# Self-attention scores: one matmul per head on 64 rows of the array instead of one per pair of heads with block-diagonal keys

## The diff under test

The keys are kept without zeros, [128, NP, S]. Each head's scores are a matmul of its own over 64 rows; even heads go to one bank, odd heads to another. The bank for that is the one that held the cross-attention outputs; these now share a bank with the self-attention outputs, with waits between the two users. The keys are copied out of PSUM in one copy of 128 partitions instead of two of 64.

```diff
-        qT, kT = buf("qT", [128, NP, S]), buf("kT", [128, NP, 2, S])
+        qT, kT = buf("qT", [128, NP, S]), buf("kT", [128, NP, S])
...
-        sc_b, csc_b, pt_b, cpt_b, pv_b, cpv_b = banks[0:6]
+        sc_b, csc_b, pt_b, cpt_b, pv_b, odd_b = banks[0:6]
+        cpv_b = pv_b
...
                         for j in range(2):
                             p = 2 * g + j
-                            last = nc.tensor.matmul(sc_b[:, j * 2 * S:(j + 1) * 2 * S], qT[:, p, :], kT[:, p, :, :],
-                                                    start=True, stop=True)
+                            for half, bank in enumerate((sc_b, odd_b)):
+                                rows = slice(half * D, (half + 1) * D)
+                                last = nc.tensor.matmul(bank[:, j * S:(j + 1) * S], qT[rows, p, :], kT[rows, p, :],
+                                                        start=True, stop=True)
...
                         need(oT_ready[(g - 1) % NG], sa_now if g else sa_now - 1)
+                        if g == 0:
+
+                            need(coT_ready[NG - 1], ca_now - 1)
+                        if g == 0 and run_ff:
+                            need(ff.tnT_ready, ff_now)
...
                             need(ff.tnT_ready, ff_now)
+                        if g == 0 and run_sa:
+
+                            need(oT_ready[NG - 1], sa_now)
                         need(coT_ready[(g - 1) % NG], ca_now if g else ca_now - 1)
...
-                def take_key(i, half):
-
+                def take_key(i):
 
                     need(k_done[i], qkv_now)
                     need(sc_done[2 * i + 1], qkv_now - 1)
-                    rows = slice(half * D, (half + 1) * D)
-                    copy(kT[rows, 4 * i:4 * i + 4, half, :], pj[i][rows, :].rearrange("p (c k) -> p c k", c=4)).then_inc(k_ready[i][half], 1)
+                    copy(kT[:, 4 * i:4 * i + 4, :], pj[i][:, :].rearrange("p (c k) -> p c k", c=4)).then_inc(k_ready[i], 1)
...
                     def sa_mask_(g):
-                        mask(g, sa_now, sc_done, sc_b, sa_mask_now, sa_mask_set, masked, least, exp_done, masked_done, S)
+                        places = [(sc_b, odd_b)[j % 2][:, j // 2 * S:(j // 2 + 1) * S] for j in range(GH)]
+                        mask(g, sa_now, sc_done, places, sa_mask_now, sa_mask_set, masked, least, exp_done, masked_done, S)
```

More of the change, by code:

```diff
@@ L777, in decoder @@
             [sem(f"sa_{k}{i}") for i in range(2)] for k in ("q_done", "k_done", "v_done", "q_ready", "v_ready"))
-        k_ready = [[sem(f"sa_k_ready{i}_{half}") for half in range(2)] for i in range(2)]
+        k_ready = [sem(f"sa_k_ready{i}") for i in range(2)]
         cq_done, cq_high_ready, cq_ready = (
@@ L793, in decoder @@
              ("up", (hid_ready,), -1),
-             ("key", (k_ready[0][0], k_ready[0][1]), 2),
+             ("key", (k_ready[0],), 2),
              ("sa_project", (sa_out,), 1),
@@ L801, in decoder @@
              ("query", (q_ready[1],), 2),
-             ("key", (k_ready[1][0], k_ready[1][1]), 2),
+             ("key", (k_ready[1],), 2),
              ("value", (v_ready[1],), 2)),
@@ L993, in sa_scores @@
                         need(q_ready[g // 2], sa_now)
-                        need(k_ready[g // 2][0], sa_now)
-                        need(k_ready[g // 2][1], sa_now)
+                        need(k_ready[g // 2], sa_now)
                         need(masked_done[(g - 1) % NG], sa_now if g else sa_now - 1)
@@ L1299, in _ @@
                 nc.gpsimd.memset(mhalf[:, :], -0.5).then_inc(zeros_done, 1)
-                nc.gpsimd.memset(kT[:, :, :, :], 0.0).then_inc(zeros_done, 1)
-                pool.wait_ge(zeros_done, 2)
+                pool.wait_ge(zeros_done, 1)
                 pool.sem_inc(const_done, 1)
@@ L1436, in centre, with mask @@
                                                 ALU.subtract, ALU.mult).then_inc(st.z_done, 1)
-                    def mask(g, now, done, bank, mask, mask_set, masked, least, exps, ready, w):
+                    def mask(g, now, done, places, mask, mask_set, masked, least, exps, ready, w):
                         held(done[g], now)
@@ L1445, in mask @@
                             h = g * GH + j
-                            last = nc.vector.tensor_tensor_reduce(out=masked[g % 2][:, j, :], in0=bank[:, j * w:(j + 1) * w], in1=mask[:, :],
+                            last = nc.vector.tensor_tensor_reduce(out=masked[g % 2][:, j, :], in0=places[j], in1=mask[:, :],
                                                                   scale=1.0, scalar=3e38, op0=ALU.add, op1=ALU.min,
@@ L1451, in sa_mask_ @@
                     def sa_mask_(g):
-                        mask(g, sa_now, sc_done, sc_b, sa_mask_now, sa_mask_set, masked, least, exp_done, masked_done, S)
+                        places = [(sc_b, odd_b)[j % 2][:, j // 2 * S:(j // 2 + 1) * S] for j in range(GH)]
+                        mask(g, sa_now, sc_done, places, sa_mask_now, sa_mask_set, masked, least, exp_done, masked_done, S)
                     def ca_mask_(g):
-                        mask(g, ca_now, csc_done, csc_b, ca_mask_now, ca_mask_set, c_masked, c_least, cexp_done, cmasked_done, SC)
+                        places = [csc_b[:, j * SC:(j + 1) * SC] for j in range(GH)]
+                        mask(g, ca_now, csc_done, places, ca_mask_now, ca_mask_set, c_masked, c_least, cexp_done, cmasked_done, SC)
                     def ca_query_low(i):
@@ L1535, in body @@
                     if run_qkv:
-                        take_key(0, 0)
-                        take_key(0, 1)
+                        take_key(0)
                     if run_ca:
@@ L1546, in body @@
                     if run_qkv:
-                        take_key(1, 1)
-                        take_key(1, 0)
+                        take_key(1)
                     if run_sa:
```

## What the kernel has to compute

```python
def _mha(s, t, kv_w, q_w, o_w, o_b, mask):
    k, v = jnp.split(s @ kv_w, 2, axis=-1)
    q = t @ q_w
    k, v, q = (_heads(k), _heads(v), _heads(q))          # H=16, D=64
    scores = jnp.einsum('bhqd,bhkd->bhqk', q, k) * D ** (-0.5)
    scores = jnp.where(mask[:, None] == 0, jnp.float32(-1000000000.0), scores)
    attn = jax.nn.softmax(scores, axis=-1)
    o = jnp.einsum('bhqk,bhkd->bhqd', attn, v)
    ...
    return o @ o_w + o_b

tn = _ln(t, norm_g, norm_b)
t = _mha(tn, tn, skv, sq, sow, sob, tgt_mask) + t        # self-attention
tn = _ln(t, norm_g, norm_b)
t = _mha(src, tn, ckv, cq, cow, cob, src_mask) + t       # cross-attention
tn = _ln(t, pg, pb)
t = t + (jax.nn.relu(tn @ w1 + b1) @ w2 + b2)            # feed-forward
```

## The kernel as it stood

| | before |
|---|---|
| time, median of 3 runs | 2938.94 us (2931.0 to 2942.95) |
| the profiled execution: span | 2934.2 us (it is one execution of those timed or like them) |
| TensorE matmuls (PE) busy | 2868.0 us (98%) |
| TensorE weight loads (PEld) busy | 2345.2 us (80%) |
| VectorE (DVE) busy | 2021.9 us (69%) |
| ScalarE (ACT) busy | 2124.2 us (72%) |
| GpSimd (POOL) busy | 1326.2 us (45%) |

### One profiled run, no edit

One profiled execution on the slowest core, in us unless ns is written; L12 is line 12 of the kernel. 1 busy time (PEld: TensorE's weight loads), 2 busy tenths in 40 slices (PEclk: granted clock), 3 DMA queues, 4 the chain that ended last, 5 costly groups with the idle time before them and its releaser, 6 DMA issues. The chain is left out here.

```text
span 2934.2 us, 77376 instructions
## 1 busy us (share of the span) xinstructions
PE 2868.0 (98%) x22096; PEld 2345.2 (80%) x22096; DVE 2021.9 (69%) x9789; ACT 2124.2 (72%) x8121; POOL 1326.2 (45%) x2155
## 2 busy tenths in 40 slices
PE   7699999999999999999999999999999999999997
PEld 5578888888888888888888888888888888888876
DVE  4476767767676777767677776767777676767764
ACT  2377777777777777777777777777777777777773
POOL 2344444444444444444444444444444444444441
PEclk9899999999999999999999999999999999999997
DMA  6400000100000010000000000010000010000000
GB/s 151 108 2 0 0 0 0 37 16 0 0 0 0 21 31 0 0 0 0 21 31 0 0 0 0 0 42 11 0 0 0 0 37 16 0 0 0 0 0 15
DMA packets 55345, 39.60 MB, mean 13 GB/s; under 512 B 20140, under 2 KB 49940, under 8 KB 55316
## 3 DMA queue, kind: packets, MB, share of 16 engines
q1 hardware_dynamic: 55236, 38.75, 4.7%
q10 hardware_dynamic: 80, 0.49, 0.1%
HBM read 31.89 MB, written 1.05 MB: 11 GB/s over the span
## 5 line engine op out<-in xcount | busy, mean ns | idle before, releaser
L1329 POOL TENSOR_TENSOR L_c_probs<-L_c_probs,L_c_part 128x480 f32<-128x480 f32 x384 | 378.9, 987 | 590.3 <-DVE L_c_part L1466 590.3
L1238 ACT ACTIVATE L_probs<-L_masked,L_least 128x128 f32<-128x128 f32 x1536 | 597.8, 390 | 58.0 <-DVE L_least L1446 49.5
L1238 ACT ACTIVATE L_c_probs<-L_c_masked,L_c_least 128x120 f32<-128x120 f32 x1536 | 583.1, 385 | 3.2 <-DVE L_c_least L1446 3.1
L1329 POOL TENSOR_TENSOR L_probs<-L_probs,L_part 128x512 f32<-128x512 f32 x384 | 399.1, 1039 | 291.7 <-DVE L_part L1466 291.7
L999 PE MATMUL bank<-L_kT,L_qT 128*128 128x256 f32 x1536 | 413.0, 391 | 3.9 <-DVE L_least L1446 3.8
L1446 DVE CUSTOM_DVE_ANT_0 L_masked<-bank,L_sa_mask_now 128x128 f32<-128x128 f32 x1536 | 352.0, 283 | 85.9 <-PE bank L999 83.5
L1446 DVE CUSTOM_DVE_ANT_0 L_c_masked<-bank,L_ca_mask_now 128x120 f32<-128x120 f32 x1536 | 337.4, 274 | 78.1 <-PE bank L1011 75.1
L1412 DVE COPY L_kT<-bank 64x512 f32<-64x512 f32 x384 | 264.5, 689 | 151.2 <-PE bank L966 145.1
L999 PEld LDWEIGHTS bank<-L_kT,L_qT 128*128 128x128 f32 x1536 | 262.1, 190 | 66.7 <-issue 39.5
L1238 ACT ACTIVATION_READ_ACCUMULATOR L_c_probs<-L_c_masked,L_c_least 128x1 f32 x1536 | 293.7, 191 | 0.0
L1238 ACT ACTIVATION_READ_ACCUMULATOR L_probs<-L_masked,L_least 128x1 f32 x1536 | 287.0, 187 | 0.0
(11 more groups left out here) (177 smaller groups left out, 6270.1 us busy)
## 6 DMA issues: line engine op xcount, KB each, us to landing
comb_q<-in_caqT SPq DMA_DIRECT2D x6, 512.0 KB, 4.9
comb_o<-in_L_xattn_ca_ow SPq DMA_DIRECT2D x6, 512.0 KB, 5.7
L_wk<-in_sa_k SPq DMA_DIRECT2D x6, 512.0 KB, 3.2
L_wq<-in_L_xattn_sa_q SPq DMA_DIRECT2D x6, 512.0 KB, 4.3
L_wv<-in_sa_v SPq DMA_DIRECT2D x6, 512.0 KB, 5.7
L_sa_wo<-in_L_xattn_sa_ow SPq DMA_DIRECT2D x6, 512.0 KB, 3.3
L_cq<-L_cq_all SPq DMA_DIRECT2D x6, 512.0 KB, 2.9
L_co<-L_co_all SPq DMA_DIRECT2D x6, 512.0 KB, 2.9
```

The costliest lines, as they stand in the source:

```text
L1238: last = nc.scalar.activation(probs[g % 2][:, j, :], masked[g % 2][:, j, :], ACT.Exp, bias=least[:, h:h + 1], scale=-1.0, accum_out=total[ ...
L1329: nc.gpsimd.tensor_tensor(probs[g % 2][:, :, :], probs[g % 2][:, :, :], bcast(part[:, g * GH:(g + 1) * GH], [S, GH, w]), ALU.mult).then_in ...
```

## Measured

New time over old: 1.0096, so slower.

The changed kernel takes 2967.73 us (median of 4 runs, 2958.86 to 2970.55), beside 2938.75 us before (now the median of four runs): a ratio of 1.0096, with a 95% interval of 1.0075 to 1.0117. It is 29 us slower, and outside the range of 2880 to 2952 us that was given. The profiled execution has a span of 2966.3 us at a granted clock of 0.989, before it was 2934.2 us at 0.990, so the clock explains nothing.

The account below looks back on a forecast made before the run. TensorE, busy for 98% of the span, was taken as the bound. The sum was 2938.9 - 160 (scores) + 80 (middle groups' gain lost) + 60 (shared bank) = 2919 us, put at 2917, range 2880 to 2952.

Parts of the forecast that it names:

- Two heads on row halves overlap, 160 us: Self-attention scores on TensorE: if heads overlap like the value outputs, each group gives back 0.42 us, 160 us over the kernel.
- The gain of the second and third group is waited away: Scores between cross-attention projection and ff_z transpose: these two groups' gain, 80 us, turns into waiting for VectorE's ff_z.
- the two sides level: At the transpose of ff_z: TensorE and VectorE's chain are level, since the transpose waited only 3.1 us over the run.
- The first and fourth group keep theirs, 80 us: Self-attention scores in the first and fourth group of each iteration: their gain, 80 us, is kept.
- The shared bank, 60 us: First cross-attention output must follow ScalarE's copy of the last self-attention output: 0.6 to 0.65 us an iteration, about 60 us.
- VectorE is not the bound where it copies the keys: Key copies out of PSUM: two instead of four, with no gain counted, as VectorE is not the bound there.
- The rival that I named: Score matmuls: heads on separate rows do not overlap, only the new wait is left, 2999 us; chance of slower 0.17.

## Afterwards

### Why the prediction was wrong

The kernel became 29 us slower (2967.7 after 2938.8 us) because the two value outputs now share a bank of PSUM, and the wait that this adds costs 76 us, while all the rest of the change brings only 47 us. The prediction had 60 us for the wait and 80 us for the rest. The rest brings less above all because each change between matmuls on the whole array and matmuls on its halves costs about 0.2 us, which the prediction put at nothing. With the bank shared and the scores left as they were, the kernel took 3017.8 us, 76.2 us over the kernel before. With the 64-row scores kept and the banks given out another way, so that the odd heads' scores share a bank with the cross-attention outputs, and one group of outputs moved to an earlier place for it, it took 2901.4 us, 1.1% less than before.

The scores of an iteration are made in four groups of four heads. The first and the fourth are called the outer groups here, the second and third the middle ones; ff_z is the normalised input of the feed-forward, which VectorE makes and TensorE transposes behind the third group. Step by step:

- **Two heads on row halves overlap, 160 us: right in kind, a little large.** The score matmuls' busy time fell from 413.0 to 275.7 us, 137 us. The forecast took its size from the busy time of the value outputs, which run two heads on column halves. Inside a run the halves overlap fully, at 0.45 us a group; the rest of a group's time lies at its borders.
- **The gain of the second and third group is waited away: right in the end, but not by the wait alone.** With the second and third group put back to one matmul per pair over 128 rows, and the keys copied in halves in both kernels, the times are 2982.5 and 2979.4 us: these two groups bring 3 us, no more than the noise. The wait before the transpose of ff_z, forecast at 80 us, took only 21.6 us more in the changed kernel (24.7 after 3.1); by the price below, the changes between whole array and halves took most of the rest, which is an estimate. Nor were the two sides level before: with GpSimd's work held back until ff_z was made, and the first cross-attention scores put ahead of the next transposes, the kernel before became 18 us faster (2921.7 us), so it already waited there, under matmuls that were still draining and so not counted as idle.
- **The first and fourth group keep theirs, 80 us: this step failed.** They bring 32 to 35 us. With the bank shared and four key copies in both, the kernel takes 3017.8 us with all scores over 128 rows and 2982.5 us with the outer groups on 64. The same comes out from the other side: of the 47 us that the change brings besides the bank, the key copies make 12 (2979.4 us with four copies again, against 2967.7) and the middle groups 3, which leaves 32. What the sum left out is a cost at every border between matmuls on the whole array and matmuls on halves of it. Eight extra 64-row matmuls in each iteration of the kernel before took 3060.8 us in one run and 3100.8 us in two: 40.0 us for two more borders in each of 95 iterations, 0.21 us each. The same split of four full-row matmuls cost 3 us. The changed scores are four runs in each iteration and have eight borders; two were there before, at the column halves beside the first and the fourth group. Six new ones at 0.21 us in 96 iterations make 121 us, an estimate from that run. Two of the six belong to the outer groups: 40 us of the 45 to 48 that their term was too large. Part of it lies in the score matmuls' own busy time and part in the neighbours': the projections between them grew from 1.79 to 1.96 and from 1.83 to 1.98 us with the same work, though 0.07 us of the first isn't the border behind it, as it is there too when full-row scores follow the projection.
- **The shared bank, 60 us: right, 16 us too small.** I read the wait as the end of ScalarE's copy less the old start of the outputs. From one group of outputs to the next it is 1.24 us now and was 0.49 us, 0.75 us an iteration, since the outputs begin only 0.15 us after the end of that copy.
- **VectorE is not the bound where it copies the keys: wrong by 12 us**, and to the good side. With four copies TensorE waits 34.9 instead of 24.7 us for ff_z, as VectorE's statistics ahead of it begin 0.50 instead of 0.39 us after the addition that they read. VectorE stands idle before that addition, so the copies' length isn't what delays it; the cause stays open.

With the measured sizes the sum closes: 2938.8 + 76 - 32 - 3 - 12 = 2968 us, with 2965 if the outer groups' 35 us are taken. The timeline gives 45 us for the 47: in the changed kernel 9.39 instead of 9.86 us pass from the first scores to what follows the fourth.

The rival that I named, no overlap of the row halves and 2999 us, did not happen; the way to the slower side was the price of going in and out of the halves.

The Trainium skill (TensorEngine Tiling (Array Packing), section "Key Properties") says that a change of tiling mode drains TensorE, and gives no price. The traces fit it: in the kernel before, a load of score weights began 0.11 us ahead of its matmul, under the running projection; in the changed one it begins with it.

Two things stay open. The borders' cost was measured for whole to rows and for whole to columns, but not for rows to columns, and the six borders' 121 us is an estimate and no measurement. And the cost of the copies was measured as a whole; one place where it shows is known, its cause is not.

### What to carry to other kernels

Before packing small matmuls on halves of the array, count the borders between shapes: here each cost about as much as two passes of 128 columns, so that of the 0.42 to 0.52 us that a group could save (0.87 to 0.97 less 0.45) some 0.32 us went there (six borders for four groups), and a run belongs beside others of the same shape. A bank that is freed for the packing by making two users share has to be priced as a wait on the busiest engine, and the pair to share is the one whose uses lie far apart: the same change with another pair, and one group of outputs moved for it, was 66 us faster. And where two engines meet with hardly any idle time between them, as at the transpose of ff_z, work taken from one of them alone brings little: scores in two runs of eight heads instead of four runs of four had fewer borders and were slower still (3022.4 us, against 2967.7), as TensorE then waited 69 us for ff_z.

### What the runs showed of the hardware

- A border between the whole array and its row halves costs 0.21 us (40.0 us for 190 of them), and the first weight load behind it isn't hidden. Column halves have about the same price: with a full-row projection put between two neighbouring groups of outputs on column halves, the three took 2.26 instead of 1.91 us, 0.17 us for each of two more borders; with a group of such outputs put between the halves of a full-row projection, 2.59 instead of 2.40 us, 0.19 us for one more.
- Within a run on row halves two passes of 128 columns go side by side in about 0.11 us (0.45 us for four such pairs), as long as one full-row pass takes (1.79 us for 16).
- VectorE's operation on 128x128 elements, from SBUF to SBUF, took 0.35 us alone and 0.99 us beside GpSimd's multiplication of 128x512. The Trainium skill (SBUF — State Buffer, section "Who interferes with whom") has the rule that such an operation can need the port pair that GpSimd also uses, and then one of them stands still for the other's whole instruction; the trace fits it: GpSimd began first (1512.09), and VectorE's operation, begun at 1512.21, ended at 1513.20, 0.07 us after GpSimd's. Holding GpSimd back brought the 0.35 us. Together with a changed order of TensorE's work it was worth 18 us in the kernel before and nothing in the kernel of 2901 us.
